# One slot schedule for the attention part of a pre-norm layer: projections and Wo pieces between attention steps

**Profiler page.** One profiled execution on the slowest core, in us unless ns is written; L12 is line 12 of the kernel. 1 busy time (PEld: TensorE's weight loads), 2 busy tenths in 40 slices (PEclk: granted clock), 3 DMA queues, 4 the chain that ended last, 5 costly groups with the idle time before them and its releaser, 6 DMA issues.

```text
span 3091.0 us, 43557 instructions; the slowest of 8 cores (3085.3 to 3091.0 us)
## 1 busy us (share of the span) xinstructions
PE 2812.0 (91%) x15104; PEld 1362.7 (44%) x15104; DVE 1000.5 (32%) x2486; ACT 753.3 (24%) x1624; POOL 225.1 (7%) x369
## 2 busy tenths in 40 slices
PE   2378996888887899999999999999999999999999
PEld 1233442455544544444444444444444444444444
DVE  3234554766666244433300133200133100233000
ACT  2123332677776811121100011100011000111000
POOL 1000001433334000000000000000000000000000
PEclk9789997999999999999999999999999999999999
DMA  9923881787787983364566644567544666545664
GB/s 196 134 80 46 106 103 21 90 103 83 85 100 122 134 189 138 123 204 150 167 181 191 182 152 151 169 191 194 168 151 155 179 192 183 164 154 167 178 182 111
DMA packets 109841, 445.47 MB, mean 144 GB/s; under 512 B 13632, under 2 KB 13888, under 8 KB 101440
## 3 DMA queue, kind: packets, MB, share of 16 engines
q1 hardware_dynamic: 90432, 335.72, 35.5%
q0 software_dynamic: 9984, 90.19, 23.8%
q10 hardware_dynamic: 9216, 16.78, 2.7%
HBM read 499.25 MB, written 100.66 MB: 194 GB/s over the span
## 4 chain that ended last, share of the span: by engine, by line
PE 78%; DVE 6%; ACT 5%; DMA 4%; issue 4%; POOL 2%; DVEq 1%; ACTq 0%; SPq 0%; POOLq 0%
PE b L1032 29%; PE b L1004 29%; PE b L957 7%; DMA xa<-x 4%; PE b L825 4%; ACT pt L767 3%; PE b L914 2%; PE b L931 2%; PE b L813 2%; PE b L860 1%; ACT sqj L747 1%; PE b L849 1%; POOL krs L424 1%; DVE ktok L573 1%; DVE qn L541 1%
## 5 line engine op out<-in xcount | busy, mean ns | idle before, releaser
L1032 PE MATMUL b<-wr,act 128*128 128x512 bf16 x4096 | 884.7, 379 | 0.0
L1004 PE MATMUL b<-qT,wr 128*128 128x512 bf16 x4032 | 870.9, 379 | 0.0
L1032 PEld LDWEIGHTS b<-wr,act 128*128 128x128 bf16 x4096 | 400.8, 98 | 483.3
L1004 PEld LDWEIGHTS b<-qT,wr 128*128 128x128 bf16 x4032 | 394.5, 98 | 475.5
L784 ACT ACTIVATE act<-t 128x512 bf16<-128x512 f32 x256 | 161.2, 630 | 1382.8 <-DVE t L680 1382.7
L767 ACT ACTIVATE pt<-b,nb 128x512 bf16<-128x512 f32 (+3 forms) x640 | 371.4, 620 | 115.0 <-PE b L914 105.7
L675 DVE TENSOR_SCALAR t<-b 128x512 f32<-128x512 f32 x256 | 177.2, 692 | 554.9 <-PE b L1004 554.9
L697 DVE TENSOR_TENSOR xr<-b,xr 128x512 f32<-128x512 f32 x64 | 44.3, 692 | 838.0 <-PE b L1032 838.0
L914 PE MATMUL b<-qT,kT 128*128 128x512 bf16 (+3 forms) x640 | 223.3, 351 | 42.5 <-ACT pt L767 29.0
L825 PE MATMUL b<-wq,ln1T 128*128 128x512 bf16 x1024 | 240.6, 390 | 0.0
L931 PE MATMUL b<-v,pt 128*128 128x129 bf16 x2176 | 228.3, 222 | 3.3 <-DVE pt L631 2.6
(11 more groups left out here) (110 smaller groups left out, 1444.3 us busy)
## 6 DMA issues: line engine op xcount, KB each, us to landing
wr<-w2b SPq DMA_DIRECT2D x256, 512.0 KB, 3.8
wr<-w1b SPq DMA_DIRECT2D x252, 512.0 KB, 3.7
w1b<-w1p POOLq DMA_DIRECT2D x64, 512.0 KB, 36.9
w2b<-w2p POOLq DMA_DIRECT2D x64, 512.0 KB, 30.9
xa<-x SPq DMA_DIRECT2D x16, 1024.0 KB, 11.7
xd<-x SPq DMA_DIRECT2D x16, 1024.0 KB, 6.0
x2s<-xd SPq DMA_DIRECT2D x16, 1024.0 KB, 4.2
xr<-x2s SPq DMA_DIRECT2D x64, 256.0 KB, 6.1
```

The source lines that it names most:

```text
L1004: mm = t.matmul(bank[4 * (tb % 2) + fc % 4], wt[:, dc * 128:(dc + 1) * 128], qT[:, dc, tb * 512:(tb + 1) * 512], start=(dc == 0), stop=(dc ...
L1032: return t.matmul(bank[b0 + tcl], act[:, col, tcl * 128:(tcl + 1) * 128], wt[:, fs * 512:(fs + 1) * 512], start=(fc == 0), stop=(fc == 63))
```

**Starting point.**

| what | value |
|---|---|
| median of 3 runs | 3093.57 us (lowest 3090.17) |
| span of the profiled execution, slowest core | 3091.0 us (all cores 3085.3 to 3091.0) |
| PE busy | 2812.0 us (91%) |
| DVE busy | 1000.5 us (32%) |
| ACT busy | 753.3 us (24%) |
| POOL busy | 225.1 us (7%) |
| matmuls of the FFN (L1004 and L1032), busy | 870.9 + 884.7 us |
| matmuls of Q (L825), K (L849), V (L860), Wo (L957), busy | 240.6, 70.3, 69.7, 225.3 us |
| software DMA queue (weights, casts) | 90.19 MB, 23.8% of 16 engines |

**Reference program.**

```python
# x: (8, 2048, 2048) f32; 16 heads of 128 (64 of them with rotary positions); latent width 512; FFN width 8192
def attn(x):
    q = rope(rmsnorm((x @ wq).heads) * q_norm_w)
    latent = x @ w_kv_down
    v = (latent @ wv).heads
    k = rmsnorm(rope(latent @ w_k_rope) ++ (latent @ w_k_nope)) * k_norm_w
    p = softmax(causal(q @ k.T / sqrt(128)))
    return (p @ v).merged @ wo

def ffn(x):
    h = x @ W1.T
    a = gelu(clip(round(h / 0.1), -32768, 32767) * 0.1)
    return a @ W2.T

x = x + attn(layernorm(x))
x = x + ffn(layernorm(x))
```

**Change tried.** The work up to the FFN is put on one table of slots. Slots -18 to -1 hold LN1, the latent, Q of group 0 and K and V of group 0, one row block a slot. Slots 0 to 287 hold attention: a slot has four tiles of 128 keys by 256 queries (1152 tiles in all), scored into a pair of PSUM banks and exponentiated by one ScalarE instruction of 896 to 1024 columns; query blocks go from the last (7) to the first (0), keys from the last to the first. Between score and P.V of a slot stand pieces of four matmuls: Q, K and V of the next group of heads in slots 0 to 221, and in slots 236 to 293 the first 20 of the 64 Wo tiles, with LN2 of their row blocks. One bank (4) takes all P.V sums, two (5 and 6) the projections, one (7) all transposes. P.V of a slot follows two slots after its score. The sums of squares are taken by a 512-column Square and Copy on ScalarE and a reduce on VectorE, in place of four Squares with accumulation; the roots are powers on GpSimd; the rotary step of nearly all K tiles moves to GpSimd. The casts of the FFN weights are issued singly, 16 before slot 0, one in every third slot after it (none from slot 200 to 225), the last 24 in the Wo tail. The other 44 Wo tiles follow the slots as a stage of their own. The FFN is the same but for the row order (last block of 512 first), a weight ring of 13 buffers with five loaded ahead, and where the buffers lie.

```diff
-STEPS = steps()
-UNIT_END = [n for n, (g, qb, hh, kt) in enumerate(STEPS) if kt == 4 * qb + 3]
...
+PER_G = 72
+NSLOT = 288
+END = 294
+P0 = -18
...
+def unit_keys(g, qq, hh, pos):
+    if (g, qq, hh) == (0, 7, 0):
+        return list(range(16))
+    keys = list(range(2 * qq + 1, -1, -1))
+    if pos == 2:
+        keys[0], keys[1] = keys[1], keys[0]
+    return keys
...
+def exp_span(n):
+    return (128 if half_only(4 * n) else 0), (896 if half_only(4 * n + 3) else 1024)
...
+def kind_of(a):
+    if not STARTS[2 * a + 1]:
+        return "A"
+    return "C" if STARTS[2 * a] else "B"
...
+SIZE = {"L": 16, "Q": 16, "K": 4, "V": 4, "W": 16}
+NWT = 20
+def plan():
+    for c in range(4):
+        add_piece(-15, "L", 0, c, 0, 16, 16)
+    for c in range(4):
+        add_piece(-15, "Q", 0, c, 0, 16, 16)
+    for c in range(4, 16):
+        add_piece(c - 18, "L", 0, c, 0, 16, 16)
+        add_piece(c - 18, "Q", 0, c, 0, 16, 16)
+        add_piece(c - 18, "K", 0, c - 4, 0, 4, 4)
+        add_piece(c - 18, "V", 0, c - 4, 0, 4, 4)
+    for t in (12, 14):
+        for kind in "KV":
+            for j in range(2):
+                add_piece(-2 if t == 12 else -1, kind, 0, t + j, 0, 4, 4)
+    qs, ks, vs = [], [], []
...
+        want = min(int(1.345 * (n + 1)) - done, 2)
+        if not qs and ks + vs and n % PER_G > 8:
+            left = len(ks) + len(vs) - 2
+            want = -(-left // max(1, PER_G + 1 - n % PER_G))
+        for _ in range(want):
+            if open_tile is None:
+                k_ok = bool(ks) and n >= LAST_S[ks[0][0] - 1, ks[0][1]] - 3 and \
+                    not any(p[0] in "QK" and p[3] == n for p in PROJ[-2:])
+                v_ok = bool(vs) and n >= LAST_S[vs[0][0] - 1, vs[0][1]] + 2
+                old_v = v_ok and n % PER_G < 8 and vs[0][0] <= n // PER_G
+                if old_v:
+                    open_tile = ["V", vs.pop(0), 0]
...
+    base = 3 * PER_G + 20
+    pieces = [(wi, lo) for wi in range(NWT) for lo in range(0, 16, 4)]
+    for j, (wi, lo) in enumerate(pieces):
+        n = base + j * (END - base) // len(pieces)
+        add_piece(n, "W", 3, wi, lo, lo + 4, 16)
...
+BANK = []
+_ring, _att = [2, 3, 4, 5, 6], 0
+for _e, (_k, _g, _t, _s) in enumerate(PROJ):
+    if _s >= -2:
+        BANK.append(5 + _att % 2)
+        _att += 1
+    else:
+        BANK.append(_ring[_e % 5])
...
+CAST = {}
+_k = 0
+for _s in range(-12, -4):
+    for _ in range(2):
+        CAST.setdefault(_s, []).append(_k)
+        _k += 1
+for _s in range(1, NSLOT, 3):
+    if not 200 <= _s < 226:
+        CAST.setdefault(_s, []).append(_k)
+        _k += 1
+NCAST = _k
+CAST_LEFT = list(range(_k, 128))
...
+            def key_rope(m):
+                b = tok[m % 4]
+                tc = PROJ[NT[m]][2]
+                xv = view(b, 0, [[128, 4], [16, 2], [1, 16]])
+                g.wait_ge(s_tk, m + 1)
+                if RANK[m] >= 1:
+                    g.wait_ge(s_ng, RANK[m])
+                g.tensor_tensor(gt1, xv, view(ck, tc * 16, [[0, 4], [0, 2], [1, 16]]), OP.mult)
+                g.tensor_tensor(gt2, xv, view(sk, tc * 16, [[0, 4], [0, 2], [1, 16]]), OP.mult
+                                ).then_inc(s_g1, 1)
+                g.wait_ge(s_g1, RANK[m] + 1)
+                g.tensor_tensor(gt1[:, :, 0, :], gt1[:, :, 0, :], gt2[:, :, 1, :], OP.add)
+                g.tensor_tensor(gt1[:, :, 1, :], gt1[:, :, 1, :], gt2[:, :, 0, :], OP.subtract
+                                ).then_inc(s_g2, 1)
+            def root(m):
+                g.wait_ge(s_tk, m + 1)
+                g.wait_ge(s_red, m + 1)
+                g.tensor_tensor(rs[m % 4], se[m % 4], half, OP.pow).then_inc(s_rs, 1)
+            def key_norm(m):
+                b = tok[m % 4]
+                g.wait_ge(s_rs, m + 1)
+                g.wait_ge(s_g2, RANK[m] + 1)
+                g.tensor_tensor(b[:, :, 0:32], view(gt1, 0, [[32, 4], [1, 32]]),
+                                view(rs[m % 4], 0, [[1, 4], [0, 32]]), OP.mult)
+                g.tensor_tensor(b[:, :, 32:128], b[:, :, 32:128],
+                                view(rs[m % 4], 0, [[1, 4], [0, 96]]), OP.mult
+                                ).then_inc(s_ng, 1)
+            for s in range(P0 - 3, END):
...
+            def reduce_rope(m):
+                v.wait_ge(s_sqr, m + 1)
+                if m >= 4:
+                    v.wait_ge(s_rs, m - 3)
+                v.tensor_reduce(ss[m % 4], sqf, axis=AX, op=OP.add).then_inc(s_sq, 1)
+                v.drain()
+                v.tensor_scalar(se[m % 4], ss[m % 4], 128.0 * 1e-6, None, OP.add
+                                ).then_inc(s_red, 1)
+                if ON_DVE[m]:
...
+            def norm(m):
+                b = tok[m % 4]
+                v.wait_ge(s_rs, m + 1)
+                v.drain()
+                v.tensor_tensor(b[:, :, 0:32], view(rt1, 0, [[32, 4], [1, 32]]),
+                                view(rs[m % 4], 0, [[1, 4], [0, 32]]), OP.mult)
+                v.tensor_tensor(b[:, :, 32:128], b[:, :, 32:128],
+                                view(rs[m % 4], 0, [[1, 4], [0, 96]]), OP.mult
+                                ).then_inc(s_nv, 1)
...
+            def av_out(u):
+                v.wait_ge(s_av, UEND[u] + 1)
+                v.reciprocal(rl, view(bank[4], 128, [[129, 2]]))
+                if u >= 4:
+                    v.wait_ge(s_T, TIDX["o", (u - 4) // 2, 0] + 1)
+                v.drain()
+                v.tensor_tensor(avt[u % 4], view(bank[4], 0, [[129, 2], [1, 128]]),
+                                view(rl, 0, [[1, 2], [0, 128]]), OP.mult).then_inc(s_avE, 1)
...
+                if 0 <= a - 1 < NSLOT and 2 * a - 1 in ENDS:
+                    av_out(ENDS[2 * a - 1])
+                if 0 <= a < NSLOT and 2 * a in ENDS and kind_of(a) == "B":
+                    av_out(ENDS[2 * a])
+                if 1 <= n <= NSLOT:
+                    mask(n - 1)
+                for e in ENDED.get(n - 1, []):
+                    if PROJ[e][0] == "V":
+                        v_copy(e)
+                    if PROJ[e][0] == "W":
+                        wo_add(PROJ[e][2], bank[BANK[e]], (s_pj, e + 1))
+                for kind, x, y in T_AT.get(n, []):
+                    t_out(kind, x, y)
+                for e in ENDED.get(n - 1, []):
+                    if PROJ[e][0] == "W":
+                        wo_stats(PROJ[e][2])
+                for m in NORM.get(n, []):
+                    if ON_DVE[m]:
+                        norm(m)
+                for m in RED.get(n, []):
+                    reduce_rope(m)
+                if n in NM_AT:
+                    shift2(NM_AT[n])
+                if 0 <= a < NSLOT and 2 * a in ENDS and kind_of(a) == "C":
+                    av_out(ENDS[2 * a])
...
+            def evac(e):
+                kind, g, t, slot = PROJ[e]
+                s.wait_ge(s_pj, e + 1)
+                if kind == "L":
+                    s.activation(latT[:, :, t * 128:(t + 1) * 128],
+                                 view(bank[BANK[e]], 0, [[128, 4], [1, 128]]), AF.Copy
+                                 ).then_inc(s_lat, 1)
+                else:
+                    m = MIDX[e]
+                    if m >= 1:
+                        s.wait_ge(s_sq, m)
+                    s.activation(view(sqf, 0, [[1, 512]]), bank[BANK[e]], AF.Square
+                                 ).then_inc(s_sqr, 1)
+                    if m >= 4:
+                        s.wait_ge(s_T, TIDX["m", m - 4, 0] + 1)
+                    s.activation(view(tok[m % 4], 0, [[1, 512]]), bank[BANK[e]], AF.Copy
+                                 ).then_inc(s_tk, 1)
...
+                    lo, hi = exp_span(n)
+                    s.wait_ge(s_S, n + 1)
+                    if n >= 3:
+                        s.wait_ge(s_av, 2 * (n - 3) + 2)
+                    s.activation(pt[n % 3][:, lo:hi], pair[n % 2][:, lo:hi], AF.Exp, bias=nb,
+                                 scale=ROOT_DK).then_inc(s_exp, 1)
+                for e in ENDED.get(n, []):
+                    if PROJ[e][0] in "QK":
+                        evac(e)
+                if n in AP_AT:
...
+            def weigh(h):
+                n = h // 2
+                if HALF_MASK[h]:
...
+                for n4 in (2 * h, 2 * h + 1):
+                    g, qq, hh, kt, first, final = TILES[n4]
+                    u = unit(g, qq, hh)
+                    if first and u >= 1:
+                        t.wait_ge(s_avE, u)
+                    if hh == 0 and qq == 7:
+                        t.wait_ge(s_vE, VIDX[EIDX["V", g, kt]] + 1)
+                    qcs = (1,) if half_only(n4) else (0, 1)
+                    for qc in qcs:
+                        at = p_col(n4, qc)
+                        mm = t.matmul(bank[4][:, qc * 129:qc * 129 + 129],
+                                      pt[n % 3][:, at:at + 128], vt[:, kt, hh, :],
+                                      start=(first and qc == qcs[0]), stop=(final and qc == 1))
...
+            for n in range(0, END):
```

(251 more changed lines are left out.)

1255 lines of the change are left out of this document (604 added, 651 removed).

**Predicted.** The prediction took PE as the limit, with Q and Wo filling attention's gaps: prologue 235, slots 660, Wo tail 175 and FFN 1769 sum to 2839 us, plus 5 for the join; it predicted 2845 us, range 2795 to 2930.

**After the run.** Faster: a run takes 4.5% less time than it did.

The changed kernel is faster: the ratio to the kernel before is 0.9546 (95% interval 0.9527 to 0.9565), with times of 2948.99 and 2954.08 us against some 3092 us, a gain of about 140. The printed median of its four runs, 3096.3 us, holds two disturbed runs, and the comparison uses the undisturbed ones. The forecast was 2845 us, range 2795 to 2930: the direction held, the size missed by 104 us.

The account below looks back on a forecast made before the run.

Parts of the forecast that it names:

- The FFN is left alone, 1769 us: FFN after the attention part: starts at 1322 us, PE is full there, and the change leaves its 1769 us alone.
- the 5 us allowed for the join to the FFN: Between the Wo tail and the FFN: 5 us added to the sum of 2839 us.
- In the old attention the exps set the step, and the Q stage is pure PE work: Kernel before: exps of 620 to 684 ns set the attention step; Q and Wo are pure PE, able to fill gaps.
- By columns 604 us of PE work in the slots, a tenth for handoffs, 660 us: Attention slots: 604 us by columns, 2.05 a slot; with a tenth allowed, 2.25 us a slot, 660 us for 294 slots.
- The way to slower: Slots: P.V matmuls cost 105 ns, single banks expose 0.8 us a slot; slots 940 us, kernel near 3130; slower: 0.02.
- 235 us for the prologue, at 11 us a row block: Stage ahead of the slots: about 11 us of PE work for each row block and a DMA start, taken as 235 us.
- 155 us for the Wo tail and 20 for bubbles: Wo tail after the slots: 44 tiles of 16 matmuls, 155 us, and 20 for transposes and bubbles.

**Why the prediction was right in direction and 104 us short.**

**The main cause of the gain: projections fill the gaps between attention steps.** Before, Q of groups 1 to 3 took 240 us, attention with K and V 543 us, and 20 of 64 Wo tiles 75 us by their share, one behind the other. Now all three take 680 us together, 178 us less. By columns, at 0.22 us for 512, the three old stages held about 635 us of PE work in 858 us and the slots hold 604 in 680: the gaps shrank from 223 to 76 us, and the other 31 us are K and V of group 0, which moved to the prologue (an estimate from the rows' counts). An experiment bears the filling out. Leaving out 952 of the filled matmuls, 209 us of PE work, shortened the slots by 45 us only, to 635: about 164 us of that work ran where PE would have stood waiting, or at least about 130, as the thinned kernel's granted clock was also lower (0.92 against 0.99). The other features named with the change do not shorten the attention by themselves. With every exp of 768 to 1024 columns split in two the stage stayed at 680.3 us. With the fill thinned out and most of Q's elementwise work taken away as well, the new attention took 601 us, no less than the old stage's 543. Whether the fill would do as well without the powers on GpSimd, the new order of keys and queries or the casts issued singly was not tested.

**"The FFN is left alone, 1769 us": right, with a small misreading.** It took 1772.6 us. The old FFN's first matmul started at 1317.7 us and not at 1322, so it took 1773 us too; the 5 us allowed for the join to the FFN covered the difference by luck.

**"In the old attention the exps set the step, and the Q stage is pure PE work": both wrong, with no effect on the sum.** In the old attention stage ScalarE was busy 405.8 of 543.1 us and waited 105.7 us for scores, more than the 29.0 us that PE waited for exps:

```profile
ACT pt L767 <- PE b L914: 105.7, 154, 3.4
PE b L914 <- ACT pt L767: 29.0, 90, 0.7
```

No engine alone set that step. The old Q stage kept PE busy for 201.8 of 239.8 us, with about 190 us of work by columns, so its own gaps are among those that the slots closed. Only Wo was pure PE work (236.3 of 238.6 us).

**"By columns 604 us of PE work in the slots, a tenth for handoffs, 660 us": right in kind, 20 us short.** PE was busy 631.5 of 680.4 us. So the work was 27 us dearer than by columns, and the rest of the slots, 49 us, was near the tenth allowed. The price by columns held for the stage; a single row does not show it. The 2176 P.V matmuls of 129 columns showed 228.3 us of busy time in the old kernel and 173.9 in the new, with each still about 221 ns long, against 121 by columns: a row counts latency that other matmuls overlap, and the rows of PE's matmuls in the slots add up to 806 us where PE was busy 631.5. The way to slower that priced P.V at 105 ns each and the single banks at 0.8 us a slot, 940 us for the slots, did not come: waits for the P.V copy were 11.8 us in all.

**"235 us for the prologue, at 11 us a row block": 38 us short.** Slot 0 began at 273 us (266 to 273 over the cores). The term that was mis-sized is the row block: about 13 us. PE's work in it is about 11 us as forecast, but a Q and a K transpose share one PSUM bank, and the second waits 2.2 us in most blocks for VectorE's copy of the first, a wait that the sum put at nothing. Putting that copy ahead of the statistics made slot 0 start 5 us earlier and turned most of the wait into one for GpSimd's K tile (18.9 us in all), so the handoffs through two engines are part of it. The whole miss is of the size of PE's waits: on one core, whose slot 0 began at 268 us, they add up to 39 us from 59 us on (59 is what 16 blocks of 11 us leave of 235), 27.6 of them for VectorE's copies. How many of them can be had back was not settled. The clock is a small part: two cores had a granted clock of 0.80 from 120 to 240 us and began slot 0 at 273 us, the other six had 0.91 to 0.94 and began at 266 to 272.

**"155 us for the Wo tail and 20 for bubbles": 46 us short, and this is the step that failed.** It priced PE and left the DMA engines out, although the change issues 24 weight casts in this very stage, where the kernel before had none. Their packets crowded out the stage's own traffic: the rows of x, one block at a time, must come back into a buffer whose last store has landed. In the changed kernel a store took up to 48.0 us to land and a load up to 33.4, one after the other; the loads of the old Wo stage took 4.9 to 7.7 us. VectorE waited 91.8 us for the rows, PE 50.5 us for VectorE, and the granted clock fell to 0.50, the lower level, in the waits. The old kernel's trace had a sign of it: three loads of x rows, issued together in its attention stage at a DMA share of 0.95, took 24.5 to 30.1 us. Without the casts the same tail took 161.7 us with PE never idle: the PE price was even high by 13 us. Where the casts went instead decided the total. Issued as a burst at the FFN's start, the same 24 casts made PE wait 81.0 us for w1b tiles and the FFN 94 us longer, and the kernel ended at 2983 us. Spread over the FFN, one for every third weight tile, they left the FFN at 1772.6 us and the kernel at 2887.6 us (ratio 0.9338), inside the forecast range. So the casts cost time by crowding and not by their volume.

The Trainium skill (DMA: Bandwidth & Descriptors, Queues, rings and completion order) states that each DMA engine takes turns between the queue rows that have work, a packet at a time. The traces agree as far as they reach: x rows kept landing in the presence of casts, only later (up to 33.4 us after issue); no run here shows the single turns.

The misses add up: 38 + 20 + 46, less 1 for the FFN, is 103 of the 104 us.

**What to carry to other kernels.**

Where one stage is held by handoffs and the next is pure matmul work, interleaving them pays most of the matmul work back; price the fill by columns, and check by thinning it out, with an eye on the granted clock. Then price each stage's DMA as well as its engines: a background copy is free only where nothing that the critical engine needs next shares the queues with a burst of it. Pace it by the consumer's progress (a semaphore every few tiles). The place alone did not help here: a burst cost more at the head of the FFN, with five weight tiles loaded ahead, than fours in the Wo tail with its three buffers of store and reload. Whether the slower pace alone would have saved the tail is open.

**What the runs showed that was not expected.**

- The same 24 casts cost about 62 us in the Wo tail, about 95 us in a burst at the head of the FFN (2983 against 2887.6 us), and nothing measurable spread over its first 70 weight tiles, at a DMA share of 0.90.
- A pow of 128x4 values on GpSimd takes 1094 ns (1042 in the kernel before), about as long as a 1024-column exp on ScalarE (1114 ns).
- After PE had stood still, its first matmuls ran at the lower level, 1.2 GHz (granted clock 0.50): 12 matmuls of 512 columns took 5.21 us after the 32.6 us wait, against 2.75 us for 12 at full clock.
